# A two-layer graph network on one core: the loop product moved to the backward sum, the bias scaled by ScalarE, loads and sort turns laid out anew

**Trace summary.** How to read it: one execution, slowest core, us unless ns; L and a number is a source line. 1 busy time by engine, 2 the same in 40 slices (tenths; PEclk the granted TensorE clock), 3 DMA queues, 4 the chain that set the end, 5 groups by cost and what they waited for, 6 DMA issues and landing times.

```text
span 4312.0 us, 48578 instructions
## 1 busy us (share of the span) xinstructions
PE 3619.8 (84%) x11150; PEld 2053.6 (48%) x11150; DVE 2407.7 (56%) x5369; ACT 1661.5 (39%) x3531; POOL 2541.1 (59%) x2650
## 2 busy tenths in 40 slices
PE   5899899989999999997888888898557777777773
PEld 2445444445555555553333333333345555555552
DVE  7767767234444444444333333333648887877787
ACT  1463333322222222223333333333336655655662
POOL 1000000057777777777777777777777777777772
PEclk9999999999999999996656655555778887888897
DMA  6233233366666666665333333334244544544555
GB/s 195 108 141 145 110 142 130 146 212 204 206 202 207 204 204 206 203 205 100 105 105 105 105 105 105 105 105 100 50 134 138 144 137 137 142 137 137 138 137 101
DMA packets 244698, 618.94 MB, mean 144 GB/s; under 512 B 55094, under 2 KB 107466, under 8 KB 244547
## 3 DMA queue, kind: packets, MB, share of 16 engines
q0 software_dynamic: 119808, 330.72, 30.1%
q1 hardware_dynamic: 124738, 286.52, 18.3%
HBM read 388.98 MB, written 228.06 MB: 143 GB/s over the span
## 4 chain that ended last, share of the span: by engine, by line
PE 48%; POOL 20%; DVE 13%; issue 10%; DMA 4%; ACT 2%; SPq 1%; DVEq 1%; ACTq 0%; POOLq 0%
PE bank L833 16%; POOL arena L526 15%; PE bank L780 10%; PE bank L842 9%; PE bank L928 7%; PE bank L887 4%; DVE arena L1384 3%; DMA arena<-table,sidx 3%; DVE arena L1058 2%; DVE arena L1059 2%; POOL xin L539 1%; POOL arena L557 1%; POOL wreg L557 1%; POOL xr L541 1%; PE bank L789 1%
## 5 line engine op out<-in xcount | busy, mean ns | idle before, releaser
L526 POOL DMA_INDIRECT arena<-table,sidx x1664 | 1613.0, 969 | 1400.4 <-DMA table<-wreg 869.6
L842 PE MATMUL bank<-arena 128*128 128x257 f32 x3328 | 1342.6, 521 | 188.6 <-DMA arena<-table,sidx 117.3
L842 PEld LDWEIGHTS bank<-arena 128*128 128x128 f32 x3328 | 707.3, 240 | 926.0 <-issue 438.4
L833 PE MATMUL bank<-wreg,hT 128*128 128x512 f32 x1568 | 742.3, 596 | 9.8 <-ACT hT L640 9.8
L780 PE MATMUL bank<-wreg,hT 128*128 128x512 f32 x1568 | 702.5, 601 | 18.1 <-ACT wreg L587 17.7
L1250 DVE TENSOR_TENSOR arena<-arena,bank 128x257 f32 x832 | 352.1, 423 | 640.7 <-PE bank L842 580.0
L1250 DVE TENSOR_TENSOR wreg<-wreg,bank 128x257 f32 x832 | 352.0, 423 | 626.9 <-PE bank L842 543.3
L646 ACT COPY wreg<-bank 128x512 f32<-128x512 f32 x392 | 229.3, 585 | 792.9 <-PE bank L833 792.9
L780 PEld LDWEIGHTS bank<-wreg,hT 128*128 128x128 f32 x1568 | 299.3, 194 | 355.6 <-issue 352.0
L1384 DVE TENSOR_TENSOR arena<-arena,bank 128x264 f32 x832 | 355.6, 427 | 193.3 <-PE bank L928 178.6
L587 ACT COPY wreg<-bank 128x512 f32<-128x512 f32 x392 | 229.3, 585 | 463.9 <-PE bank L780 440.5
(11 more groups left out here) (196 smaller groups left out, 3318.0 us busy)
## 6 DMA issues: line engine op xcount, KB each, us to landing
table<-wreg SPq DMA_DIRECT2D x392, 512.0 KB, 3.1
arena<-table,sidx POOLq DMA_INDIRECT x1664, 2.8
wreg<-locd SPq DMA_DIRECT2D x52, 512.0 KB
hTd<-hT SPq DMA_DIRECT2D x49, 128.0 KB, 2.6
xin<-hTd SPq DMA_DIRECT2D x49, 128.0 KB, 3.0
xr<-in_x SPq DMA_DIRECT2D x6, 896.0 KB, 11.1
wreg<-segd SPq DMA_DIRECT2D x52, 96.5 KB
arena<-gtab,sidx POOLq DMA_INDIRECT x288, 2.8
```

The source lines that it names most:

```text
L526: pool.indirect_dma_start(rows[:, t % 16, 0:D], None, table[s], bass.IndirectOffsetOnAxis(sidx[s][:, t:t + 1], 0)).then_inc(gathered[t % 1 ...
L833: mm = nc.tensor.matmul(bank[g % 2][:, :], hT[:, 0, c, :], wrel[:, 2 * g:2 * g + 2, c, :], start=(c == 0), stop=(c == 1))
L842: nc.tensor.matmul(bank[4 + u % 4][:, 0:DA], oh[:, u, :], rows[:, u, 0:DA], start=True, stop=True).then_inc(agg_done, 1)
```

**Starting point.**

- median of 3 runs: 4321.97 us (4321.08 to 4327.97)
- profiled execution: 4313.77 us, span 4312.0 us
- PE busy: 3619.8 us, 84% of the span
- DVE busy: 2407.7 us, 56%
- ACT busy: 1661.5 us, 39%
- POOL busy: 2541.1 us, 59%
- chain that ended last: PE 48%, POOL 20%, DVE 13%, issue 10%, DMA 4%

**Computes.**

```python
h = relu(layernorm(x))                               # x: 6250 x 256
s = h @ loop_weight; s = s + s + self_bias           # the loop product
fwd = segment_sum(((h @ Wf[r])[src] + bf) * inv_deg(dst), dst)   # 100000 edges, r of 16 relations
bwd = segment_sum(((h @ Wb[r])[dst] + bb) * inv_deg(src), src)
x = x + s + fwd + bwd
h = relu(layernorm(x))
x = x + attention(h, src, dst) + b1                  # 8 heads, softmax over the edges of each dst
```

**Modification.**

- The loop product is no longer made and added in the first stage. In the third stage the block's features are read again from HBM, TensorE makes the product after the eighth tile of each turn of the loop, and VectorE adds it and the self bias after the sixteenth.
- Between the sums, ScalarE scales the backward bias into a ring of eight rows ahead of GpSimd, and GpSimd only adds it; GpSimd waits for the store of x1 before the third batch of gathers and no longer before the first.
- The first block of x and the first weights are loaded first, block 0 by itself; the x loads from the fourth on are issued between the table stores. VectorE's preparation of the keys comes behind the first statistics.
- The turns of the sorts: one a block, behind the last relation (in one block two), where up to six turns of each sort came in pairs; the second sort starts three blocks later.

```diff
+    FIRST = [0, 1] + list(range(CH, NB + 1, CH))
+    NX = len(FIRST) - 1
...
-        self.first = [(3, 6), (23, 26)]
-        self.segments = 27
+        self.first = [(3, 6), (26, 29)]
+        self.segments = 30
...
-        for s, b in enumerate((5, 25)):
-            left = self.TURNS
-            while left:
-                n = min(left, 2 if left > self.TURNS - 6 else 1)
-                self.turns_at[s][b] = n
-                left -= n
-                b += 1
-            assert b <= nb
+        for s, (b, twice) in enumerate(((5, 0), (28, 1))):
+            for i in range(self.TURNS - twice):
+                self.turns_at[s][b + i] = 2 if i < twice else 1
...
+            load_x(0)
+            load_w(0)
+            load_x(1)
+            load_w(1)
             for j, a in enumerate((dst, src, typ)):
                 sp.dma_start(raw[0:EP, j, :], a.rearrange("(p w) -> p w", w=EW)).then_inc(loaded, 16)
...
+            for g in range(2, GR):
+                load_w(g)
+            load_x(2)
...
                 table_rows(0, b)
+                if b % CH == 0 and b // CH + 3 < NX:
+                    load_x(b // CH + 3)
...
             table_rows(1, NB - 1)
+            sp.wait_ge(hT_again, NB + 1)
+            for b in range(NB):
+                if b:
+                    sp.wait_ge(loop_psum, b)
+                sp.dma_start(xin[:, :], hTd[b * P:(b + 1) * P, :]).then_inc(own_in, 16)
...
-            pool.wait_ge(deg_ready, 1)
             for b in range(NB):
                 a = x_all[:, b, :]
-                if b:
-                    pool.wait_ge(src_bias, b)
-                pool.tensor_scalar(xin[:, :], bias_rows[:, 2, :], has[1][:, b:b + 1], None, ALU.mult).then_inc(pool_mul, 1)
-                pool.wait_ge(pool_mul, b + 1)
-                pool.tensor_tensor(a, a, xin[:, :], ALU.add).then_inc(src_bias, 1)
+                pool.wait_ge(src_scaled, b + 1)
+                pool.tensor_tensor(a, a, rows[:, b % 8, 0:D], ALU.add).then_inc(src_bias, 1)
...
-            pool.wait_ge(x1_out, 16)
+            pool.wait_ge(src_bias, NB)
             pool.wait_ge(agg_done, 2 * T + RING)
             for n in range(NBATCH):
+                if n == 2:
+                    pool.wait_ge(x1_out, 16)
...
+            def scaled_bias(b):
+
+                if b >= 8:
+                    act.wait_ge(src_bias, b - 7)
+                nc.scalar.activation(rows[:, b % 8, 0:D], bias_rows[:, 2, :], ACT.Copy, scale=has[1][:, b:b + 1]).then_inc(src_scaled, 1)
+
+            AHEAD = CH + 5
+            act.wait_ge(deg_ready, 1)
+            for b in range(AHEAD):
+                scaled_bias(b)
...
-                        own_rows(b)
                     if g == 2 and len(turns) == 2:
                         turn(*turns[0])
-                    if g == 3 and len(turns) == 1:
-                        turn(*turns[0])
-                    if g == 7 and len(turns) == 2:
-                        turn(*turns[1])
+                    if g == 7 and turns:
+                        turn(*turns[-1])
...
+            def own_rows(it):
+                pe.wait_ge(own_in, 16 * (it + 1))
+                pe.wait_ge(self_taken, it + 1)
+                for c in range(2):
+                    mm = nc.tensor.matmul(bank[1][:, 0:D], xin[:, c * P:(c + 1) * P], wl[:, c, :], start=(c == 0), stop=(c == 1))
+                mm.then_inc(loop_psum, 1)
...
+                    if nodes and k and u == 7:
+                        own_rows(it)
...
+            for c in range(2):
+                statistics(c)
+                inverse_deviation(c)
+                normalised_x(c)
+            link(V.memset(keys[0], INFKEY))
...
-                if b:
-                    own_rows(b - 1)
...
+            def own_rows(b):
+                a = xr[:, bass.ds(b * D, D)]
+                dve.wait_ge(loop_psum, b + 1)
+                link(V.tensor_tensor(a, a, bias_rows[:, 0, :], ALU.add))
+                V.scalar_tensor_tensor(a, bank[1][:, 0:D], 2.0, a, ALU.mult, ALU.add).then_inc(self_taken, 1)
...
                 mean_of(0, accf, it)
                 sum_tiles(1, accb, it, False)
+                own_rows(it)
```

More of the change, by code:

```diff
@@ L277, in build @@
         dv = sem("dv")
-        x_in = [sem(f"x_in{c}") for c in range(NCH)]
+        x_in = [sem(f"x_in{c}") for c in range(NX)]
         w_in = [sem(f"w_in{g}") for g in range(GR)]
@@ L289, in build @@
         self_taken = sem("self_taken")
+        own_in = sem("own_in")
         rel_psum = sem("rel_psum")
@@ L330, in build @@
         deg_ready = sem("deg_ready")
+        src_scaled = sem("src_scaled")
         src_bias = sem("src_bias")
@@ L385, in _, with load_x, load_w @@
         def _(sp):
+            def load_x(c):
+                b0, b1_ = FIRST[c], FIRST[c + 1]
+                if c == NX - 1:
+                    b1_ -= 1
+                sp.dma_start(x_all[:, b0:b1_, :], x[b0 * P:b1_ * P, :].rearrange("(b p) d -> p b d", p=P)).then_inc(x_in[c], 16)
+            def load_w(g):
+                sp.dma_start(wrel[:, 2 * g:2 * g + 2, :, :], wf[2 * g:2 * g + 2, :, :].rearrange("r (c i) o -> i r c o", i=P)).then_inc(w_in[g], 16)
+            load_x(0)
+            load_w(0)
@@ L387, in _ @@
+            load_x(1)
+            load_w(1)
             for j, a in enumerate((dst, src, typ)):
                 sp.dma_start(raw[0:EP, j, :], a.rearrange("(p w) -> p w", w=EW)).then_inc(loaded, 16)
[L390 to L411, removed]
+            sp.dma_start(wl[:, :, :], wloop.rearrange("(c i) o -> i c o", i=P)).then_inc(w_all, 16)
+            for c in range(2):
+                sp.dma_start(w1x[:, c, 0:DH].rearrange("p (h f) -> p h f", f=F1)[:, :, 0:F_HEAD],
+                             w1[c * P:(c + 1) * P, :].rearrange("i (h f) -> i h f", h=H)).then_inc(w_all, 16)
@@ L413, in table_rows @@
+            for j, b in enumerate((bself, bf, bb, b1)):
+                sp.dma_start(bias_rows[:, j, :], b.partition_broadcast(P)).then_inc(w_all, 16)
+            for j, b in enumerate((att_src, att_dst)):
+                sp.dma_start(att_rows[:, j, :], b.rearrange("h f -> (h f)").partition_broadcast(P)).then_inc(w_all, 16)
+            for g in range(2, GR):
+                load_w(g)
+            load_x(2)
             def table_rows(s, it):
@@ L422, in _ @@
                 table_rows(0, b)
+                if b % CH == 0 and b // CH + 3 < NX:
+                    load_x(b // CH + 3)
+                if b % CH == 0 and b // CH + 3 == NX - 1:
+                    sp.wait_ge(x_tail_zero, 1)
+                    sp.dma_start(x_all[0:N - full_rows, NB - 1, :], x[full_rows:N, :]).then_inc(x_in[NX - 1], 16)
                 if b == plan.segments:
@@ L566, in _ @@
                 pool.tensor_tensor(r, r, rden[:, b, :].unsqueeze(2).to_broadcast([P, H, F_HEAD]), ALU.mult).then_inc(pool_mul, 1)
-                pool.wait_ge(pool_mul, NB + b - DVE_BLOCKS + 1)
+                pool.wait_ge(pool_mul, b - DVE_BLOCKS + 1)
                 pool.tensor_tensor(xb, xb, r, ALU.add).then_inc(pool_fin, 1)
@@ L574, in deviations @@
                 act.wait_ge(var_ready, c + 1)
-                nc.scalar.activation(rstd[:, c * CH:(c + 1) * CH], mv[:, c * CH:(c + 1) * CH, 1], ACT.Sqrt, bias=eps[:, 0:1]).then_inc(std_ready, 1)
+                nc.scalar.activation(rstd[:, FIRST[c]:FIRST[c + 1]], mv[:, FIRST[c]:FIRST[c + 1], 1], ACT.Sqrt, bias=eps[:, 0:1]).then_inc(std_ready, 1)
             def features(b):
@@ L610, in take_segments @@
                 nc.scalar.copy(loc_out[0:n, c % 2, :], bank[2][0:n, P:2 * P]).then_inc(loc_copied, 1)
+            deviations(0)
             act.wait_ge(consts, NCONST)
-            deviations(0)
             features(0)
+            deviations(1)
             h0, h1 = plan.hist[1]
@@ L624, in _ @@
                         take_turn(*turns[0])
-                    if g == 3 and len(turns) == 1:
-                        take_turn(*turns[0])
-                    if g == 7 and len(turns) == 2:
-                        take_turn(*turns[1])
+                    if g == 7 and turns:
+                        take_turn(*turns[-1])
                     if h0 <= b < h1 and g < per and (b - h0) * per + g < NB:
@@ L632, in _ @@
                         take_segments(b - plan.segments - 1)
-                    if g == 4 and b % CH == 3 and b // CH + 1 < NCH:
-                        deviations(b // CH + 1)
+                    if g == 4 and b % CH == 3 and b // CH + 2 < NX:
+                        deviations(b // CH + 2)
             act.sem_inc(hT_again, 1)
@@ L681, in take_node_rows @@
                 nc.scalar.copy(grow[b % 2], bank[2 + b % 2][:, 0:DH]).then_inc(n_grow, 1)
+            def scaled_bias(b):
[6 more added lines that the diff above has]
+                scaled_bias(b)
             for c in range(NCH):
-                act.wait_ge(var_ready, NCH + c + 1)
+                act.wait_ge(var_ready, NX + c + 1)
```

(72 more changed lines are left out.)

**Effect.** Change in run time: -2.5%.

The changed kernel takes 4211.9 us (median of 4 runs, 4211.05 to 4212.5) against 4322.58 us for the kernel before: a ratio of 0.9749 (95% interval 0.9737 to 0.9761), 110.7 us less. The profiled execution of before was itself 9 us under its median (4313.77 us), so the two traces explain 102.8 us, the difference of their spans; in one other session the kernel before spread from 4308 to 4322 us, in another from 4321.7 to 4323.2 us, and what makes that spread stays open.

The account below looks back on a forecast made before the run. TensorE bounds the forward projection, POOL gathers the backward sum and attention, POOL's loop the stretch between the sums. Gains of 75 us (first stage) and 28 us (between the sums) less 5 us make 98 us: 4224 us, range 4180 to 4265.

Parts of the forecast that it names:

- The loop product, 42 us: First stage, forward projection: taking the product, 0.86 us per block at full clock, out of 49 blocks removes 42 us from TensorE's path.
- The turns spread over the blocks: First stage: spreading double turns removes most of TensorE's 43.7 us of waits for sort pieces; 25 us counted, some pieces still late.
- The loads, 14 us of head start less 6 us: Kernel start: fewer loads ahead and a small first block bring first stores 14 us forward; x loads between stores return 6 us.
- The backward sum, 5 us lost: Backward sum, paced by POOL gathers: the added loop product mostly hides behind the ring of 16 tiles, costing 5 us.
- strongest way to a slower kernel: Backward sum: product and VectorE additions stall over 4 us in each of 49 turns, costing 200 us, about 4330 us; slower 0.04.
- Between the sums, 28 us: Between the sums: POOL's loop from 2.1 to 1.75 us per block, 17 us, plus some 11 us from the x1 store: 28 us.
- The later wait for the x1 store: Before the attention gathers: the 8.27 us x1 store no longer holds back the first gathers, some 11 us with its waits.

**Why the prediction was right in total, and which of its terms were not.**

The forecast was 4224 us, faster; the kernel took 4211.9 us, 110.7 us less than before. The main cause is the forward projection at the start: by the traces the sums behind it begin 92.1 us earlier, because TensorE, which sets its pace, starts 12.2 us earlier in it, is busy 51.6 us less and idle 28.7 us less. The two largest parts: with the sort turns put back as before (the first six of each sort in pairs, the single ones in the middle of a block, the second sort three blocks earlier) the changed kernel took 4273.4 us, 61.5 us more; with the loop product alone put back into this stage it took 4251.5 us, 39.6 us more.

- **The loop product, 42 us from 49 blocks at 0.86 us.** Right where turns are spread: put back, it moved the end of the stage by 38.3 us. Beside turns in pairs it costs only 25.8 us: there TensorE is busy 35.7 us longer with it but idle 9.8 us less, as part of the freed time turns into waits for the sort (51.6 us without the product, 45.1 us with it). The gains of the two parts are therefore not to be added: both put back cost 83.8 us in the trace, where the forecast had 42 and 25, 67 us.
- **The turns spread over the blocks, 25 us out of 43.7 us of waits.** This is the term that was mis-sized most: pairs put back cost 58.0 us in the trace, 45.5 us if the product is put back as well. The step that failed took the waits for the whole cost and expected 19 us of them to stay. Only 7.4 us stayed, and the waits had a second cost: for the same 2018 matmuls TensorE was idle 37.4 us longer with pairs and also busy 20.8 us longer. After an 8.1 us wait a turn's eight transposes took 1.97 us, at the half clock (1.2 of 2.4 GHz), where without a wait they take 1.04 us. Of the 51.6 us of waits with pairs, 34.7 us stand in the six blocks that take two turns. The place of the single turns and the later start of the second sort were not undone by themselves.
- **The loads, 14 us of head start less 6 us.** The net was about right: with the loads back in the old order and all ahead of the stores the kernel took 4222.8 us, 10.9 us more. The way there was another, and that the part given back, 6.2 us, has the forecast size is luck: the head start was 17 us (the third block's transposes at 51.09 us, 68.22 before), and what was given back went to a wait for VectorE's block counts and the slow matmuls behind it, not to the x loads between the stores. ScalarE waited for the stage buffer only 3.6 us between 100 and 850 us.
- **The backward sum, 5 us lost.** Right: the two sums together took 4.5 us longer. GpSimd's gathers, one in 1.25 us, kept the pace, and TensorE had room for the product: without it, it was idle 121 of 900 us there. The forecast's strongest way to a slower kernel, a stall of over 4 us in each of 49 turns, did not come; its time was also added up wrongly, as 200 us on top of 4224 us is 4424 us and not 4330.
- **Between the sums, 28 us.** Too much: 16.3 us. With the scaling put back on GpSimd the kernel took 4222.4 us, 10.5 us more, where 17 us was forecast: GpSimd's adds of the bias came every 2.04 us before and 1.88 us after (98.0 and 90.2 us from first to last), and the forecast had 2.1 and 1.75. It counted VectorE's own work alone, but in the changed kernel VectorE still waited 9.9 us for GpSimd and 6.0 us for ScalarE there. The later wait for the x1 store brought 7.7 us by the traces (27.8 us from the last add to the first gather, 20.1 after) and not 11, since the gathers then wait 5.6 us for the last rows of their own table. That part was not undone by itself.

Two misses thus partly cancel, and that the total came as near as 12 us is in part luck: about 17 us too little in the first stage, 12 us too much between the sums. The rest of the distance is mostly the 8 us by which the timed runs differ more than the traces.

**What to carry to other kernels.**

Where TensorE sets the pace, spread what another engine feeds to it evenly, so that no two pieces fall due within the time that one piece takes: a wait costs its own length, and each of the seven longest with the pairs (4.76 to 8.10 us) was followed by matmuls at half clock. Work that another stage can do is worth moving to one that another engine paces, as the loop product was here; but two changes to one stage must be sized together, since each changes what the other is worth (38.3 us or 25.8 us for the product). A head start is worth only what the next engine in line can follow (17.7 us of it became 9.8 us here).

**What the runs showed of the hardware.**

With the product added to its work in the backward sum, TensorE was less busy there. The stretch from 2000 to 2900 us (length; busy us and instructions of PE, PEld, DVE, ACT, POOL; granted clock, DMA share, GB/s), kernel before:

```profile
2000.00:2900.00 900.00, 778.98 (x1456) 339.89 (x1456) 351.89 (x818) 328.91 (x824) 677.17 (x715) 0.60 0.36 104
```

Kernel after:

```profile
2000.00:2900.00 900.00, 698.23 (x1613) 351.73 (x1612) 379.89 (x894) 321.85 (x806) 681.59 (x718) 0.74 0.39 111
```

The changed kernel with the product back in the first stage:

```profile
2000.00:2900.00 900.00, 772.56 (x1443) 331.86 (x1442) 348.19 (x810) 323.75 (x811) 680.70 (x721) 0.61 0.37 105
```

With 157 more matmuls TensorE is busy 81 us less, because the granted clock is 0.74 and not 0.60 of 2.4 GHz, a mean over times at 1.2 and at 2.4 GHz; without the product it is 0.61 again. The four traces with the product in this sum have 0.72 to 0.75, the three without it 0.59 to 0.61. The gathers number 715, 718 and 721: the stage is no faster for it, as GpSimd paces it. In the sum the clock goes to and fro. TensorE's timeline before, where a tile (x2) waits about half a microsecond for its rows, then takes 0.71 us, and the next one 1.22 us:

```profile
2069.37 0.71 PE L842 MATMUL bank<-arena 128*128 128x257 f32 x2 [0.56 <-DMA arena<-table,sidx]
2070.65 1.22 PE L842 MATMUL bank<-arena 128*128 128x257 f32 x2 [0.57 <-DMA arena<-table,sidx]
```

After, the product (L847) closes a stretch without gaps, and the tiles behind it take 0.70 us:

```profile
2065.44 3.68 PE L856 MATMUL bank<-arena 128*128 128x257 f32 x6
2068.92 1.51 PE L847 MATMUL bank<-wl,xin 128*128 128x256 f32 x4
2070.26 1.03 PE L856 MATMUL bank<-arena 128*128 128x257 f32 x4
2071.69 0.70 PE L856 MATMUL bank<-arena 128*128 128x257 f32 x2 [0.39 <-DMA arena<-table,sidx]
```

That the clock is at its full level for a larger share of the sum with the product is shown by the runs without it. These also lack the second reading of the features and VectorE's two additions in the sum; which of the three raises the clock, and how tile by tile, stays open. The Trainium skill, "TensorE: Matmul & The Clock Gate", section "A second HAM failure mode: psum-queue depth-cycling", reports of another kernel, in bf16, that short idle times between groups of matmuls came often enough to make the clock go back and forth between its two levels; the traces agree here, with tiles of 0.71 and 1.22 us side by side, each after an idle time of 0.56 or 0.57 us.
